# Attention of a two-layer model: scores by groups of heads, small state products, and rows, decays and keys by way of DRAM

## What was changed

- The turned rows x^T that the gates phase forms are stored to DRAM; the delta phase loads them (`turned_in`) in place of forming them again by ACT, PE and ACT (`norm_x`, `turn_x`, `keep_xt`).
- Cumulated decays g go to DRAM in two parts (high and low), turned; `decays` then sums two loaded rows, ln(beta) - g (kept in SBUF in two parts) and the mask in four fp32r products, in place of an fp32 product over decays that POOL had spread. So beta sits in the exponent, and the scores use K and Q in place of beta K.
- exp(g) goes to DRAM with every row written HD = 16 times, and DVE multiplies the turned queries by what is loaded of it (`faded_q`), in place of POOL's product and a second pair of transposes.
- The scores lie by groups of heads on the partitions: two banks in place of four.
- The keys that update the state go through DRAM to such a layout (`keys_out`, `keys_in`), and the state's products become 32x32 blocks: ACT no longer spreads the state for them, only for the outputs.
- The outputs' within-chunk part takes 4 heads in one product. Order of stages on every engine, and one slot fewer.

The diff, cut to its core:

```diff
+    for b in range(NBLK):
+        e.wait_ge(S.a_xt, 2 * b + 2)
+        for k in range(KD):
+            turned = bass.AP(tensor=B.xT_dram, offset=k * P * NT * P + b * 512, ap=[[NT * P, P], [1, 512]])
+            e.dma_start(turned, M.XT[b % 2][k]).then_inc(S.xt_out[b % 2], 16)
     taps_store(e, B, M, S)
+    for part, ready, src in ((0, 1, M.g_hiT), (1, 2, M.g_loT)):
+        e.wait_ge(S.a_g_rows, ready)
+        rows = bass.AP(tensor=B.g_dram, offset=part * NT * NH * P, ap=[[P, P], [P * P, 4], [1, P]])
+        e.dma_start(rows, src.rearrange("p (c n) -> p c n", c=4)).then_inc(S.g_out, 16)
+    e.wait_ge(S.a_g_rows, 3)
+    for c in range(4):
+        each = bass.AP(tensor=B.eg_dram, offset=c * P * HD * P, ap=[[HD * P, P], [P, HD], [1, P]])
+        e.dma_start(each, bcast_mid(M.egT[:, c * P:(c + 1) * P], HD)).then_inc(S.g_out, 16)
+    for i in range(2):
+        e.wait_ge(S.xt_out[i], 32 * NBLK // 2)
+    e.wait_ge(S.g_out, 96)
...
-    v.reciprocal(M.beta, w0)
-    v.wait_ge(S.wo_in, 16)
+    seq(v.scalar_tensor_tensor(out=M.lnb, in0=w1[:, NG:], scalar=0.0, in1=w2[:, NG:], op0=ALU.min, op1=ALU.subtract))
+    v.wait_ge(S.a_g, 1)
...
-SLOTS = NT + LAG_OUT + 1
+SLOTS = NT + LAG_OUT
...
+    def turned_in(t):
+        if t >= 2:
+            e.wait_ge(S.p_vg, t - 1)
+        src = bass.AP(tensor=B.xT_dram, offset=t * P, ap=[[NT * P, P], [P * NT * P, KD], [1, P]])
+        e.dma_start(M.xT[t % 2].rearrange("p (k n) -> p k n", k=KD), src).then_inc(S.p_in[t % 2], 16)
+
+    def decays_in(t):
+        if t >= 2:
+            e.wait_ge(S.f_d, t - 1)
+            e.wait_ge(S.f_qgt, t - 1)
+        for part in range(2):
+            rows = bass.AP(tensor=B.g_dram, offset=part * NT * NH * P + t * NH * P, ap=[[512, 4], [1, 512]])
+            e.dma_start(M.G[t % 2][4 * part:4 * part + 4, :], rows).then_inc(S.f_in[t % 2], 16)
+        src = bass.AP(tensor=B.eg_dram, offset=t * NH * HD * P, ap=[[P, P], [P * P, G2], [1, P]])
+        e.dma_start(M.egT[t % 2].rearrange("p (g n) -> p g n", g=G2), src).then_inc(S.f_in[t % 2], 16)
+
+    def keys_out(t):
+        e.wait_ge(S.p_kd, t + 1)
+        dst = bass.AP(tensor=B.Kd_dram, offset=t * P * DM, ap=[[SUB, P], [SUB * P, 8], [1, SUB]])
+        e.dma_start(dst, M.Kd_tok[t % 2].rearrange("p (n c) -> p n c", n=8)).then_inc(S.k_out[t % 2], 16)
+
+    def keys_in(t):
+
+        e.wait_ge(S.k_out[t % 2], 16 * (t // 2 + 1))
+        if t >= 2:
+            e.wait_ge(S.k_in[t % 2], 64 * (t // 2))
+        if t >= 7:
+            e.wait_ge(S.s_b, 2 * (t - 6))
+        for r in range(4):
+            src = bass.AP(tensor=B.Kd_dram, offset=t * P * DM + 8192 * r, ap=[[SUB, SUB], [1024, 8], [1, SUB]])
+            dst = M.Kd[t % 7][SUB * r:SUB * r + SUB, :].rearrange("p (n c) -> p n c", n=8)
+            e.dma_start(dst, src).then_inc(S.k_in[t % 2], 16)
...
+    for n in range(-1, SLOTS):
+        at(turned_in, n + 1)
+        at(decays_in, n)
+        at(keys_out, n - 1)
+        at(keys_in, n - 2)
         at(within_out, n - LAG_FORM)
...
     def decays(t):
-        pe.wait_ge(S.f_du, t + 1)
+
+        pe.wait_ge(S.f_in[t % 2], 48 * (t // 2 + 1))
         if t > 0:
             pe.wait_ge(S.f_at, t)
-        pe.matmul(bank[0][:], B.after, M.DU, start=True, stop=False)
+        ends = (B.ident_r, M.nb[0][:, t * NH:(t + 1) * NH].bitcast(F32R)), (B.ident_r, M.nb[1][:, t * NH:(t + 1) * NH].bitcast(F32R))
+        pe.matmul(bank[0][:], B.group_r[0:8, :], M.G[t % 2][0:8, :].bitcast(F32R), start=True, stop=False)
+        for ident, nb in ends:
+            pe.matmul(bank[0][:], ident, bcast_last(nb, SUB), start=False, stop=False)
         pe.matmul(bank[0][:], B.ident_r, B.unseen_r.unsqueeze(1).to_broadcast([P, NH, SUB]), start=False, stop=True).then_inc(S.f_d, 1)
...
-    def turn_kb(t):
-        pe.wait_ge(S.p_kb, t + 1)
-        pe.wait_ge(S.p_qg, t + 1)
-        if t > 0:
-            pe.wait_ge(S.f_at, t)
-        for i, src in enumerate((M.Kb, M.Qg)):
-            for g in range(G2):
-                mm = pe.transpose(bank[2][:, (2 * i + g) * P:(2 * i + g + 1) * P], src[:, g * P:(g + 1) * P], B.ident)
-        mm.then_inc(S.f_kb_ps, 1)
...
-                pe.matmul(bank[6][SUB * q:SUB * q + SUB, g * P:(g + 1) * P], M.UT[:, g * P + SUB * q:g * P + SUB * q + SUB], B.ident,
-                          start=(g == 0), stop=False, skip_group_check=True)
+                for r in range(4):
+                    rows = slice(SUB * r, SUB * r + SUB)
+                    pe.matmul(bank[6][rows, (2 * q + g) * SUB:(2 * q + g + 1) * SUB], M.UT[rows, g * P + SUB * q:g * P + SUB * q + SUB],
+                              B.ident[rows, SUB * r:SUB * r + SUB], start=(s == 0 and g == 0), stop=False, skip_group_check=True)
 
     def from_state(t, half):
 
         if half == 0:
             pe.wait_ge(S.u_wt, t + 1)
-            pe.wait_ge(S.s_wide0, t + 1)
+            if t == 0:
+                pe.wait_ge(S.zero, 1)
+            else:
+                pe.wait_ge(S.s_x, 2 * t)
         else:
-            pe.wait_ge(S.s_wide2, t + 1)
-        X = M.wide[0] if half == 0 else M.wide[2]
+            pe.wait_ge(S.s_x, 2 * t + 1)
+        X = M.S0[t % 2] if half == 0 else M.X1
         for s in range(2):
             q = 2 * half + s
             for g in range(G2):
-                i = pe.matmul(bank[6][SUB * q:SUB * q + SUB, g * P:(g + 1) * P], M.WT[:, g * P + SUB * q:g * P + SUB * q + SUB],
-                              X[:, (2 * s + g) * P:(2 * s + g + 1) * P], start=False, stop=(g == G2 - 1), skip_group_check=True)
+                for r in range(4):
+                    rows = slice(SUB * r, SUB * r + SUB)
+                    i = pe.matmul(bank[6][rows, (2 * q + g) * SUB:(2 * q + g + 1) * SUB], M.WT[rows, g * P + SUB * q:g * P + SUB * q + SUB],
+                                  X[rows, (2 * s + g) * SUB:(2 * s + g + 1) * SUB], start=False, stop=(s == 1 and g == 1), skip_group_check=True)
         i.then_inc(S.s_ws, 1)
 
     def to_state(t, half):
         pe.wait_ge(S.s_y, 2 * t + half + 1)
-        pe.wait_ge(S.p_kd, t + 1)
         if half == 0:
-            if t >= 2:
-                pe.wait_ge(S.o_x, t - 1)
-            else:
-                pe.wait_ge(S.p_xt, t + LAG_SCAN + 1)
+            pe.wait_ge(S.k_in[t % 2], 64 * (t // 2 + 1))
         for s in range(2):
             q = 2 * half + s
             for g in range(G2):
-                for c in range(4):
-                    at_c = g * P + SUB * c
-                    i = pe.matmul(bank[6 + s][SUB * c:SUB * c + SUB, g * SUB:(g + 1) * SUB], M.Kd[t % 7][SUB * q:SUB * q + SUB, at_c:at_c + SUB],
-                                  M.yq[t % 2][q][SUB * q:SUB * q + SUB, at_c:at_c + SUB], start=True, stop=True)
+                for r in range(4):
+                    rows = slice(SUB * r, SUB * r + SUB)
+                    i = pe.matmul(bank[6][rows, DM + (2 * s + g) * SUB:DM + (2 * s + g + 1) * SUB],
+                                  M.Kd[t % 7][rows, (4 * g + q) * SUB:(4 * g + q + 1) * SUB],
+                                  own_columns(M.y[t % 2], q, g, r)[rows], start=True, stop=True)
         i.then_inc(S.s_b, 1)
 
     def outputs(t):
@@ -1374,23 +1460,23 @@
             pe.wait_ge(S.o_sq, t)
             pe.wait_ge(S.o_sb, t)
         pe.wait_ge(S.s_y, 2 * t + 2)
-        for h in range(NH):
+        for g in range(G2):
+            for e in range(2):
+                for q in range(4):
+                    at_n = ((2 * g + e) * 4 + q) * SUB
+                    o = bank[5][SUB * q:SUB * q + SUB, g * P:(g + 1) * P].rearrange("p (r e d) -> p e r d", e=2, d=HD)[:, e]
+                    y = M.y[t % 2][:, q * DM + g * P + e * 64:q * DM + g * P + (e + 1) * 64].rearrange("p (r d) -> p r d", d=HD)
+                    pe.matmul(o, M.AT[t % 6][:, at_n:at_n + SUB], y, start=(g == 0 and e == 0), stop=False, skip_group_check=True)
+        pe.wait_ge(S.s_wide, 2 * t + 2)
+        for g in range(G2):
             for q in range(4):
-                pe.matmul(bank[5][SUB * q:SUB * q + SUB, h * HD:(h + 1) * HD], M.AT[t % 6][:, h * SUB:(h + 1) * SUB],
-                          M.yq[t % 2][q][:, h * HD:(h + 1) * HD], start=(h == 0), stop=False, skip_group_check=True)
-        pe.wait_ge(S.s_wide0, t + 1)
-        pe.wait_ge(S.s_wide1, t + 1)
-        for q in range(4):
-            X = M.wide[q // 2]
-            for g in range(G2):
+                X = M.wide[q // 2]
                 i = pe.matmul(bank[5][SUB * q:SUB * q + SUB, g * P:(g + 1) * P], M.QgT[t % 7][:, g * P + SUB * q:g * P + SUB * q + SUB],
                               X[:, (2 * (q % 2) + g) * P:(2 * (q % 2) + g + 1) * P], start=False, stop=(g == G2 - 1), skip_group_check=True)
         i.then_inc(S.s_o, 1)
...
-    for n in range(-1, SLOTS):
+    for n in range(SLOTS):
         Z = n - LAG_SCAN
         at(from_values, Z, 0)
+        at(from_state, Z, 0)
         at(project_qk, n)
-        at(project_o, n - LAG_OUT - 1)
-        at(from_state, Z, 0)
+        at(to_state, Z, 0)
```

(145 more changed lines are left out.)

292 lines of the change are left out of this document (144 added, 148 removed).

## What the kernel has to compute

```python
x = x + 0.5 * L0_ffn(layernorm(x))
x = x + attn(layernorm(x))            # below
x = x + 0.5 * L0_ffn(layernorm(x)); ...   # and three further parts

q = l2norm((x @ Wq).reshape(Bb, Tt, H, K)) / np.sqrt(K)
k = l2norm((x @ Wk).reshape(Bb, Tt, H, K))
v = (x @ Wv).reshape(Bb, Tt, H, K);  gate = (x @ Wg).reshape(Bb, Tt, H, K)
beta = jax.nn.sigmoid(x @ Wb)
decay = -jnp.exp(A_log)[None, None, :] * jax.nn.softplus(x @ Wa + dt_bias)
...                                   # v and k_beta are scaled by beta, chunks of C
g = jnp.cumsum(decay per chunk, axis=-1)
L = jnp.where(tril, jnp.exp(g[..., :, None] - g[..., None, :]), 0.0)
P = jnp.where(strict, jnp.einsum('bhncd,bhnmd->bhncm', k_beta, k) * L, 0.0)
Ainv = ...                            # by products of P
v = Ainv @ v;  k_cumdecay = Ainv @ (k_beta * jnp.exp(g)[..., None])
def step(S, inp):
    attn = jnp.where(tril, jnp.einsum('bhck,bhmk->bhcm', q_i, k_i) * L_i, 0.0)
    v_new = v_i - kcd_i @ S
    o_i = q_i * jnp.exp(g_i)[..., None] @ S + attn @ v_new
    S_new = S * jnp.exp(g_last)[..., None] + jnp.einsum('bhck,bhcd->bhkd', k_i * jnp.exp(g_last - g_i)[..., None], v_new)
    return (S_new, o_i)
o = rms_normalized(o) * norm_w * jax.nn.silu(gate)
return o.reshape(Bb, Tt, D) @ Wo
```

## Where the time went without the edit

| | |
|---|---|
| time, median of 3 runs | 1331.66 us (1327.06 to 1335.44) |
| profiled execution, span | 1324.3 us |
| busy: PE / PE weight load | 1095.8 us (83%) / 756.8 us (57%) |
| busy: DVE / ACT / POOL | 914.5 us (69%) / 599.8 us (45%) / 764.6 us (58%) |
| matmul instructions | 15690 |
| DMA packets, bytes | 192722, 70.97 MB, mean 54 GB/s |
| of them under 512 B | 139296 |

### Profiler output for the unedited kernel

One profiled execution on the slowest core, in us unless ns is written; L12 is line 12 of the kernel. 1 busy time (PEld: TensorE's weight loads), 2 busy tenths in 40 slices (PEclk: granted clock), 3 DMA queues, 4 the chain that ended last, 5 costly groups with the idle time before them and its releaser, 6 DMA issues. The chain is left out here.

```text
span 1324.3 us, 38881 instructions
## 1 busy us (share of the span) xinstructions
PE 1095.8 (83%) x15690; PEld 756.8 (57%) x15690; DVE 914.5 (69%) x2426; ACT 599.8 (45%) x1517; POOL 764.6 (58%) x807
## 2 busy tenths in 40 slices
PE   3999985767888888888888887667999989699978
PEld 2888752334455555555554555545888866245456
DVE  3877653278778878887787787823666526799953
ACT  2344353334556656665665665454334334111143
POOL 3666504775778778877786883343666527510045
PEclk9999987777999999999998997786999989799979
DMA  9000000112222222223222222110000013845002
GB/s 250 1 1 1 1 21 8 32 33 65 66 51 59 66 51 48 61 66 66 49 61 61 49 50 66 35 35 1 1 1 1 0 39 85 237 132 160 1 32 96
DMA packets 192722, 70.97 MB, mean 54 GB/s; under 512 B 139296, under 2 KB 187808, under 8 KB 192544
## 3 DMA queue, kind: packets, MB, share of 16 engines
q1 hardware_dynamic: 190944, 65.86, 20.4%
q10 hardware_dynamic: 1600, 2.62, 0.6%
HBM read 43.03 MB, written 21.23 MB: 49 GB/s over the span
## 5 line engine op out<-in xcount | busy, mean ns | idle before, releaser
L1670 DVE TENSOR_TENSOR delta_tmp<-delta_PR 128x30 f32<-128x30 f32 (+14 forms) x480 | 176.3, 367 | 7.3
L1672 DVE TENSOR_TENSOR delta_PR<-delta_PR,delta_tmp 128x30 f32<-128x30 f32 (+14 forms) x480 | 169.1, 352 | 13.5
L1772 POOL TENSOR_TENSOR delta_rs<-delta_rs_work,minus_half 128x32 f32<-128x32 f32 x32 | 175.3, 5477 | 2.7
L1523 ACT ACTIVATE delta_wide<-delta_S 32x128 f32<-32x128 f32 x256 | 78.6, 307 | 47.1 <-DVE delta_S L1694 43.9
L1249 PE MATMUL psum<-both_w_in,delta_xT_t 128*128 128x512 f32 x128 | 85.3, 801 | 17.4 <-DVE delta_Kn L1626 15.8
L1823 POOL TENSOR_TENSOR delta_o_rs<-delta_o_work,minus_half 128x16 f32<-128x16 f32 x32 | 96.3, 3010 | 2.7
L501 POOL TENSOR_TENSOR ffn_H<-ffn_hid,ffn_H 128x512 fp32r<-128x512 f32 x48 | 61.7, 1292 | 59.6 <-DVE ffn_H L467 59.6
L501 POOL TENSOR_TENSOR first_H<-first_hid,first_H 128x512 fp32r<-128x512 f32 x48 | 61.7, 1292 | 53.6 <-DVE first_H L467 53.6
L1322 PE MATMUL psum<-delta_T,delta_pad 128*32 128x128 f32 x2048 | 78.5, 294 | 4.8 <-DMA delta_T<-inverse_scratch 4.6
L1349 PE MATMUL psum<-delta_wide,delta_WT 128*32 128x128 f32 x512 | 43.7, 290 | 45.0 <-ACT delta_wide L1523 45.0
L1322 PEld LDWEIGHTS psum<-delta_T,delta_pad 128*32 128x32 f32 x2048 | 69.3, 119 | 7.3 <-DMA delta_T<-inverse_scratch 6.4
(11 more groups left out here) (273 smaller groups left out, 2889.7 us busy)
## 6 DMA issues: line engine op xcount, KB each, us to landing
within_scratch<-delta_PT SPq DMA_DIRECT2D x128, 64.0 KB, 1.9
delta_PR<-within_scratch SPq DMA_DIRECT2D x16, 512.0 KB, 3.6
inverse_scratch<-delta_PR SPq DMA_DIRECT2D x16, 512.0 KB, 2.6
delta_T<-inverse_scratch SPq DMA_DIRECT2D x128, 64.0 KB, 2.3
space_T<-taps_scratch SPq DMA_DIRECT2D x8, 1024.0 KB, 5.5
X<-taps_scratch SPq DMA_DIRECT2D x8, 1024.0 KB, 8.8
X<-in_x SPq DMA_DIRECT2D x32, 128.0 KB, 9.9
late_X<-X SPq DMA_DIRECT2D x64, 64.0 KB, 2.0
```

The costliest lines, as they stand in the source:

```text
L1523: i = a.activation(states(wide)[rows, :, SUB * c:SUB * c + SUB], states(X)[rows, :, :], ACT.Copy)
L1670: i = v.tensor_tensor(t3, column.to_broadcast([P, j, n_after]), row.to_broadcast([P, j, n_after]), ALU.mult)
L1672: i = v.tensor_tensor(after, after, t3, ALU.add)
L1772: seq(g.tensor_tensor(M.rs, M.rs_work, B.minus_half[:], ALU.pow))
```

## A guess before measuring

The prediction saw no engine full, each waiting on turns of the state's loop, with DVE the new floor at 16.0 us a slot. Its sum was 1332 - 63 (slots) - 12 (dropped slot) + 24 (gates) = 1281 us, range 1235 to 1328.

## On the chip

The kernel now needs 3.3% less time.

The changed kernel takes 1288.34 us (median of 4 runs, 1286.95 to 1290.48) against 1331.47 us before: a ratio of 0.967, 95% interval 0.9628 to 0.9712. In its trace the profiled execution of after spans 1288.6 us, and that of before 1324.3 us, which is 7 us under the median time; in every run whose own time is known the span is 1.8 to 1.9 us shorter than that time (here 1290.48 us). So the two traces locate 36 of the 43 us.

The account below looks back on a forecast made before the run.

Parts of the forecast that it names:

- The slot: Chunked recurrence: a slot takes 17.2 us, 1.9 less than 19.1; over some 33 full slots -63 us.
- VectorE as the floor: Recurrence slot: DVE (VectorE) gains one product of 0.4 us and is the floor at 16.0 us.
- TensorE's work: Recurrence slot: PE (TensorE) goes from 15.7 us to about 13.6, by less transposing, state products and outputs against dearer decay products.
- two pairs of transposes gone: PE in the recurrence slot: loses two pairs of transposes, 1.3 us.
- small state products: PE in the recurrence slot: saves about 1.2 us in the small state products.
- outputs: PE in the recurrence slot: saves 1 us in the outputs.
- decays: PE in the recurrence slot: pays 1.4 us, as products of 0.59 (two records) and 0.80 become four of 0.80.
- The stage of the gates: Gates stage before the recurrence: grows by net 24 us, 22 for the 16-fold decay write and about 2 for longer work.
- The longer work: Gates stage: the longer work on the split decays adds about 2 us.
- One slot fewer: End of the recurrence: one slot fewer gives -12 us.
- The whole sum: Whole kernel: 1332 - 63 - 12 + 24 = 1281 us; faster by over 1% given 0.76.
- The other side: Recurrence: nine more transfers a slot in one in-order queue come late, slot stays 19.1 us: 1344 us; slower by over 1%, 0.13.

## Review

### Why the prediction came out right, and which of its terms did not

**The outcome and its main cause.** The forecast was 1281 us; measured were 1288.3 us, 43 us less than before (ratio 0.967). The slot of the recurrence, the time from one tile to the next, fell from 19.1 to 17.0 us. That gave 57.8 us by the profile from the first to the last tile and another 6.5 us in the last slots; the stage of the gates took 26.1 us back. The main cause that a run shows is that two spreads of the state left the loop in which the state is carried from tile to tile. With them put back the kernel took 1324.2 us, 36 us more: 27.3 us of it from the first to the last tile, 8.9 us in the last slots, and VectorE's work unchanged. That is somewhat over half of the 64 us that the recurrence gained.

The rest has no cause that was isolated. With 2.5 us of unread GpSimd products in place of those removed the kernel took 1313.3 us, 26.2 us more from first to last tile, and with both edits 1337.4 us and 46.2 us more. But beside these unread products VectorE's instructions grew longer, and its work rose from 15.5 to 16.3 us a slot. The two products of its substitution took 394 and 374 ns in the mean there, 372 and 341 without them, and no more than 373 and 349 beside the products that the change removed. So 0.8 us of the 1.0 us that the slot rose can be VectorE's. How much of the gain is GpSimd's lighter load stays open; the smaller work of TensorE (16.0 to 15.0 us a slot) and of ScalarE (11.9 to 10.5) and the order of the other stages are candidates, no more.

**The slot.** The forecast was 17.2 us with the loop freed of two spreads and GpSimd freed of about 2.2 us; measured 17.0, with GpSimd freed of 2.3 (14.9 to 12.7). The first of the two reasons holds. The 1.9 us, however, were put down without a sum that leads to them, so that they came this close is in part luck. The 2.5 us of spreads were worth 1.0 us of slot.

**VectorE as the floor.** The forecast added one product of 0.4 us to VectorE and took 16.0 us of work a slot as what bounds it. The work did not grow: 15.4 us before, 15.5 after over a long stretch (322.9 and 363.5 us in 400), so it is 91% busy, up from 81%. That it is the floor fits this, its short waits (1.2 us in 80 for the scores), and the run with GpSimd's products put back, where its work rose by 0.8 us and the slot by 1.0; no run took work from VectorE, so it was not shown.

**TensorE's work.** The forecast had it fall by 2.1 us a slot; it fell by 1.0, to 15.0 (334.0 and 352.4 us in 400, times the slot). The table counts time that two records share for the earlier one.

| term, us a slot | forecast | measured |
|---|---|---|
| two pairs of transposes gone | -1.3 | -1.0 |
| small state products | -1.2 | -0.6 |
| outputs | -1.0 | -0.9 |
| decays | +1.4 | +0.2 |
| scores | 0 | +0.8 |
| everything else, unchanged in the program | 0 | +0.5 |

The largest misses stand in opposite directions. The decay products were priced at four products of 0.80 us (and the records that the forecast names, 0.59, 0.59 and 0.80, would give 1.2 more and not 1.4); they cost next to nothing more, by the timelines of before and of after:

```profile
571.04 1.02 PE L1266 MATMUL psum<-delta_DU,consts 128*128 128x512 f32 x2
571.50 0.80 PE L1267 MATMUL psum<-unseen_r,ident_r 128*128 128x512 f32 x1
```

```profile
561.17 0.50 PE L1366 MATMUL psum<-delta_G,row_group_r 8*128 8x512 f32 x1
561.60 0.70 PE L1368 MATMUL psum<-both_nb,ident_r 128*128 128x512 f32 x2
562.13 0.40 PE L1369 MATMUL psum<-unseen_r,ident_r 128*128 128x512 f32 x1
```

Columns: start us, us, engine, line. Before (the first pair) they run from 571.04 to 572.30, 1.26 us; after from 561.17 to 562.53, 1.36 us. Records overlap: the mask's product has 0.80 us before and 0.40 us after, and ends 0.24 and 0.23 us behind the record ahead of it. And the scores, which the forecast left as they were, went from about 1.2 to 1.95 us a slot (last section).

**The stage of the gates.** Forecast +24 us, 22 for the 16-fold write of 4.2 MB and 2 for longer work; measured +26.1. The sum came out by luck, since its two terms missed in opposite directions. Written once, the decays let the first tile's root come 15.3 us earlier, so the write is 15.3, and the rest is 10.8. The write holds the next load for 17.2 us, 1 MB for 4.1 us, where the forecast took the 5.5 us of a load. The longer work was mis-sized by a factor of five: the phase's store of the taps, behind VectorE's last copies, is issued 9.0 us later, since high and low parts, their transposes, two copies and a permuting product stand in one chain on three engines.

**One slot fewer.** Forecast -12 us; from the last tile's root of q and k to the next phase the kernel took 6.5 us less, and these are not the dropped slot's. From GpSimd's last root for the outputs (the reciprocal square root of their norm) to the next phase it is 8.7 us before and after, since the dropped slot held only the last tile's output projection and what adds it to x. And with the two spreads put back, still one slot fewer, the stretch takes 129.3 us, against 126.9 before. The forecast priced the dropped slot like a full one; it was worth about nothing.

**The whole sum.** Forecast were -63 - 12 + 24 = -51 us; the profile has -57.8 - 6.5 + 26.1 in these places and +2.5 behind them, -35.7, and the other 7 of the 43 us lie between the traces and the medians. The recurrence was overrated by 11 us in all.

**The other side.** It would have been 1344 us, if nine more transfers a slot in one in-order queue came late. A small part of it came: TensorE waits for the inverse, a transfer that was there before, 15.7 us between 350 and 750 us, some 0.7 us a slot, and its matmuls did not wait for it before. The view of waits of after, that stretch:

```profile
PE psum L1404 <- DMA delta_T<-inverse_scratch: 15.7, 12, 2.3
```

Whether the queue is slower or the shorter slot only asks sooner, no run separates. In that stretch nothing waited for one of the new loads; they are issued a slot ahead. The Trainium skill, page "DMA: Bandwidth & Descriptors", section "Specifications", lists 512 bytes as the least size for line rate. The trace has 209,024 packets below that, 72% of all as before the change, and the DMA share of the stretch rose from 0.25 to 0.47; no run here changed the packets' size alone, so what the small ones cost is not shown. On the path they do not appear.

### What to carry to other kernels

In a software pipeline in which four engines hand turns to each other, no term passes on in full: 2.5 us of copies in the loop of the state were worth 1.0 us of slot. Work put on another engine to test its load can slow the fullest one: here 2.5 us of GpSimd products made VectorE's own work 0.8 us longer, so such a test is read together with the busy time of every engine. Before stages that wait for each other across engines are moved, look at what each waits for: with the gating moved ahead of GpSimd's root of 5.5 us, where VectorE had not yet scaled the outputs, the kernel before took 1383 us, and with it left behind the root 1329 us; in the kernel after, the root ahead of the fade and the gating cost 165 us. Before a slot at the end of a pipeline is counted as a gain, look at what it still holds. Where the last act of a phase is a big write, look at which load stands behind it in the same queue: 15.3 us went there, and reading a row 16 times in place of writing it 16 times took 11.6 us off the kernel.

### What the runs showed of the hardware

**The same 64 small records took 1.07 us in one placement and 1.95 us in another.** The scores are the same 64 records of 32x32 weights with 128 columns before and after. Before they went over all pairs of row group and column group into four banks, after only over the four pairs on the diagonal into two. The timelines of before and of after:

```profile
561.19 1.07 PE L1300 MATMUL psum<-delta_MV,delta_KbT 32*32 32x128 f32 x64
```

```profile
553.64 1.95 PE L1388 MATMUL psum<-delta_MV,delta_KT 32*32 32x128 f32 x64
```

1.07 us before, 1.95 after, at about the same length of one record (281 and 269 ns in the mean of a long stretch). After, the records start in fours within 20 ns, each four 109 ns behind the one ahead in most cases; before, the first sixteen start within about 124 ns in most tiles. In 12 of the 32 tiles of before, waits inside the set draw it out to 2.5 to 3.3 us; the busy time of a set is 1.2 us there in the mean (25.8 us for 21 sets between 350 and 750 us) and 1.95 after (46.8 us for 24). The Trainium skill, "TensorE: Matmul & The Clock Gate", section "Measured speedup vs the span model", has a speedup of 10.6 for 16 tiles of 32x32 and of 3.07 for 4 row tiles. The trace agrees in direction, with a ratio of 1.8 here; which of the two differences, tiles or banks, makes it, no run here separates.

**A matmul's record can hold time that it shares with its neighbour.** The product of the mask with the identity, 128x512 in fp32r, has a record of 0.80 us behind an fp32 product of two records and of 0.40 us behind other fp32r products, with the same operands; it ends 0.24 us behind its neighbour in the first case and 0.23 us in the second. A row's mean of a matmul is a price only beside the rows that run next to it.

**VectorE's products took twice as long beside some of GpSimd's.** With the unread products on GpSimd, a product of 128x228 on VectorE took 0.87 us beside one of 128x512 on GpSimd and 0.38 us beside GpSimd's root for the outputs; one of 128x238 took 0.85 us beside GpSimd's products of 128x256 and 0.41 us beside the root.
